# Token tower kernel, loop over batches: the residual behind GpSimd's other work, one batch's split and the own weights one step sooner, half of a key and value product ahead of its variance

### Which function is being tuned?

```python
h = take(emb, x) @ tok                                   # 8 x 256 tokens, 128 -> 256
n = layernorm(h)
q, k, v = split(relu(n @ attn_qkv.T), heads=32)          # linear attention, head size 8
vk = einsum('bnhe,bnhd->bhed', [v, 1], k)
nd = einsum('bhed,bnhd->bnhe', vk, q)
h1 = h + (nd[..., :8] / (nd[..., 8:] + 1e-15)) @ attn_proj.T + attn_bias
q, k, v = split(layernorm(h1) @ ffn_qkv, heads=16)       # softmax attention, head size 16
sim = mean over heads of cos(q, guide)                   # for every token of every batch
pos = (sim - min(sim)) / (max(sim) - min(sim)) > 0.9     # min and max over all tokens
a = softmax attention with keys of the token's own class (5 register tokens in both)
out = h1 + a @ ffn_proj + ffn_bias
```

### What was edited?

Four moves, and no operation is added or removed.

- GpSimd adds `b_ffn` to `h1` (`resid`) after the split of `fproj`, behind `add_guided_bias(6)`, no longer ahead of the split of the key weights.
- Step 1, batch 2's split: ScalarE's high part is put first in the step, and VectorE's low part ahead of the variances of batch 1.
- Step 1, the own weights: ScalarE's high parts of `tok` and `aproj_t` are put ahead of `save_mix(0)`, VectorE's low parts ahead of `mask_heads(1)`. Three small VectorE copies and a memset that stood behind them go to step 5.
- Step 1, TensorE: the key and value product of batch 1's first 128 tokens is put ahead of the variance product of batch 1.

```diff
--- before.py
+++ after.py
@@ -403,10 +403,6 @@
             gather(5)
             add_guided_bias(3)
 
-            pool.wait_ge(h1_ready, 1)
-            pool.wait_ge(bias_in, 32)
-            nc.gpsimd.tensor_tensor(resid[:, :, :], h1[:, :, :],
-                                    b_ffn[:, :].unsqueeze(1).to_broadcast([P, T, C]), ALU.add).then_inc(resid_ready, 1)
             second_of_keys()
             gather(6)
             add_guided_bias(4)
@@ -433,6 +429,10 @@
             pool.wait_ge(fproj_hi, 1)
             nc.gpsimd.tensor_tensor(w_fproj[1][:, :, :], fproj[:, :, :], w_fproj[0][:, :, :].bitcast(F32),
                                     ALU.subtract).then_inc(fproj_lo, 1)
+            pool.wait_ge(h1_ready, 1)
+            pool.wait_ge(bias_in, 32)
+            nc.gpsimd.tensor_tensor(resid[:, :, :], h1[:, :, :],
+                                    b_ffn[:, :].unsqueeze(1).to_broadcast([P, T, C]), ALU.add).then_inc(resid_ready, 1)
 
             pool.wait_ge(sim_ready, 1)
             nc.gpsimd.tensor_copy(sim3[:, :, :],
@@ -585,13 +585,16 @@
             for b in range(NB):
                 if b >= 2:
                     square(b - 2)
+                if b == 1:
+                    save_embeddings(b + 1)
                 if b <= 1:
                     root_of_variance(b)
                 if b == 1:
                     save_guided_part(b)
-                    save_embeddings(b + 1)
                 save_kv(b, 0)
                 save_kv(b, 1)
+                if b == 1:
+                    own_batch(b)
                 if b == 0:
                     guided_bias()
                     save_q(b)
@@ -608,8 +611,6 @@
                                              bias=eps_t[:, 0:1]).then_inc(ln2_root, 1)
                 if b:
                     save_q(b)
-                if b == 1:
-                    own_batch(b)
                 if 1 <= b < NB - 2:
                     save_embeddings(b + 2)
                 if b >= 4:
@@ -890,6 +891,7 @@
                     dve.wait_ge(own_hi, 2)
                     nc.vector.tensor_tensor(w_aproj[1][:, :, :], aproj_t[:, :, :], w_aproj[0][:, :, :].bitcast(F32),
                                             ALU.subtract).then_inc(own_lo, 1)
+                if b == 5:
                     dve.wait_ge(const_pool, 9 + GH)
                     nc.vector.tensor_copy(ident_bf[:, :], ident[:, :])
                     nc.vector.memset(cls_off[:, 0:3:2, :], 0.0)
@@ -921,12 +923,12 @@
                 if b >= 2:
                     save_guided(b - 2)
                 if b == 1:
+                    second_of_embeddings(b + 1)
                     variances(b)
                 if b >= 1:
                     denominators(b - 1)
                 if b == 1:
                     scales(b)
-                    second_of_embeddings(b + 1)
                 if b == 0:
                     variances(b)
                     scales(b)
@@ -943,7 +945,7 @@
                     norms(b - 2)
                 if b == 2:
                     own_statistics()
-                elif b != 1:
+                else:
                     own_batch(b)
                 if b == 0:
                     repeat_bias()
@@ -954,7 +956,7 @@
                     second_of_gq_mix()
                 if b >= 1:
                     second_of_mix(b - 1)
-                    if b in (1, 2):
+                    if b == 2:
                         own_batch(b)
                     if b + 1 < NB:
                         scales(b + 1)
@@ -1338,8 +1340,9 @@
                 nd_product(b - 1)
                 if b == 1:
                     turn_embeddings(b + 1)
+                kv_product(b, 0)
+                if b == 1:
                     variance_product(b)
-                kv_product(b, 0)
                 kv_product(b, 1)
                 if b + 1 < NB:
                     variance_product(b + 1)
```

### What did one profiled run look like?

One profiled execution on the slowest core, in us unless ns is written; L12 is line 12 of the kernel. 1 busy time (PEld: TensorE's weight loads), 2 busy tenths in 40 slices (PEclk: granted clock), 3 DMA queues, 4 the chain that ended last, 5 costly groups with the idle time before them and its releaser, 6 DMA issues.

```text
span 117.8 us, 2582 instructions; the slowest of 8 cores (115.0 to 117.8 us)
## 1 busy us (share of the span) xinstructions
PE 107.6 (91%) x949; PEld 81.2 (69%) x951; DVE 84.9 (72%) x287; ACT 58.9 (50%) x125; POOL 40.5 (34%) x66
## 2 busy tenths in 40 slices
PE   4999989869999789999899999899799999999971
PEld 1475767748998678989898999796653345434640
DVE  4436834377829999999569798989847679927852
ACT  3123063176327858798098576722641015897210
POOL 2787760048800893457161752300000201100000
PEclk9999999999999999999999999999999679999997
DMA  2793887001110001006104343000000000000002
GB/s 50 177 276 99 131 198 241 0 3 31 36 28 0 0 3 53 0 22 135 26 22 110 96 96 83 1 0 0 0 6 6 4 0 3 7 1 0 0 3 89
DMA packets 7432, 6.00 MB, mean 51 GB/s; under 512 B 1023, under 2 KB 6908, under 8 KB 7420
## 3 DMA queue, kind: packets, MB, share of 16 engines
q1 hardware_dynamic: 6634, 4.66, 16.1%
q0 software_dynamic: 512, 1.05, 3.9%
q10 hardware_dynamic: 274, 0.13, 0.4%
HBM read 3.94 MB, written 0.26 MB: 36 GB/s over the span
## 4 chain that ended last, share of the span: by engine, by line
PE 64%; DVE 26%; issue 4%; ACT 3%; POOLq 0%; POOL 0%; DVEq 0%
PE ps L1133 7%; PE ps L1237 6%; PE ps L1169 5%; PE ps L1161 5%; PE ps L1204 4%; PE ps L1457 4%; DVE mx L1049 3%; PE ps L1446 3%; PE ps L1176 3%; PE ps L1301 3%; DVE var_terms L790 2%; PE ps L1332 2%; PE ps L1480 2%; PE ps L1212 2%; PE ps L1466 2%
## 5 line engine op out<-in xcount | busy, mean ns | idle before, releaser
L339 POOL DMA_INDIRECT emb<-in_embeddings,ids x16 | 15.6, 973 | 5.0 <-issue 2.6
L383 POOL TENSOR_TENSOR gq_part<-gq_part,gq_bias 128x544 f32<-128x544 f32 x6 | 8.3, 1386 | 16.7 <-ACT gq_part L515 16.6
L1133 PE MATMUL ps<-warm 128*128 128x512 bf16 x29 | 11.9, 481 | 1.7 <-DVE warm L681 1.5
L522 ACT ACTIVATE kv<-ps,rs 128x512 f32<-128x512 f32 x16 | 10.4, 682 | 3.1 <-PE ps L1169 2.8
L1049 DVE TENSOR_REDUCE mx<-ps 128x2 f32<-128x512 f32 x16 | 10.4, 686 | 1.7 <-PE ps L1419 1.1
L659 ACT ACTIVATE ex<-ps 128x522 f32<-128x522 f32 x16 | 9.0, 603 | 1.8 <-PE ps L1446 1.7
L1204 PE MATMUL ps<-vk,q_t 128*128 128x144 f32 x64 | 9.2, 286 | 0.0
L1204 PEld LDWEIGHTS ps<-vk,q_t 128*128 128x128 f32 x64 | 8.4, 190 | 0.1
L1169 PE MATMUL ps<-qkv_emb_hi,emb_t_hi 128*128 128x512 f32 x16 | 7.0, 435 | 0.0
L501 ACT ACTIVATE gq_sq<-gq 128x512 f32<-128x512 f32 x7 | 4.4, 626 | 5.1 <-DVE gq L783 5.0
L1161 PE MATMUL ps<-gq_gram_hi,emb_t_hi 128*128 128x400 f32 (+1 forms) x16 | 5.4, 339 | 1.3 <-DVE emb_t_lo L738 1.0
(11 more groups left out here) (272 smaller groups left out, 304.7 us busy)
## 6 DMA issues: line engine op xcount, KB each, us to landing
aqkv<-in_attn_qkv_t SPq DMA_DIRECT2D x3, 256.0 KB, 5.2
q_st<-qk_parts SPq DMA_DIRECT2D x12, 64.0 KB
k_st<-qk_parts SPq DMA_DIRECT2D x12, 64.0 KB
fkv<-in_ffn_qkv SPq DMA_DIRECT2D x1, 512.0 KB, 6.6
aproj_b<-in_attn_proj_bias SPq DMA_DIRECT2D x1, 257.0 KB, 7.1
fq<-in_ffn_qkv SPq DMA_DIRECT2D x1, 256.0 KB, 6.9
emb<-in_embeddings,ids POOLq DMA_INDIRECT x16, 3.4
aproj_t<-in_attn_proj_t SPq DMA_DIRECT2D x1, 256.0 KB, 5.1
```

Of the source, the lines that this page charges most:

```text
L339: nc.gpsimd.indirect_dma_start(out=emb[:, n, :], out_offset=None, in_=embeddings, in_offset=bass.IndirectOffsetOnAxis(ap=ids[:, n:n + 1].b ...
L383: nc.gpsimd.tensor_tensor(gq_part[:, b % 3, :, :], gq_part[:, b % 3, :, :], gq_bias[:, :].unsqueeze(1).to_broadcast([P, T, GW]), ALU.add). ...
L522: nc.scalar.activation(kv[:, t, :, :, 0:QP].rearrange("p k j c -> p (k j) c"), ps[:, BK + t, :].rearrange("p (k c) -> p k c", c=QP), ACT.R ...
L1133: mm(ps[:, bank, :], warm[:, 0:P], warm[:, :], start=True, stop=True)
```

### How long did it take before?

| | us |
|---|---|
| time, median of 3 runs (lowest to highest) | 118.97 (118.71 to 119.28) |
| time of the profiled execution | 119.56 |
| its span on the slowest core (all cores 115.0 to 117.8) | 117.8 |
| TensorE matmuls busy | 107.6 (91%) |
| VectorE busy | 84.9 (72%) |
| ScalarE busy | 58.9 (50%) |
| GpSimd busy | 40.5 (34%) |
| chain that ended last: TensorE, VectorE, issue, ScalarE | 64%, 26%, 4%, 3% |

### What happened to the run time?

The kernel now needs 1.1% less time.

| | before | after |
|---|---|---|
| time, median (lowest to highest), 5 executions of each | 119.19 us (118.71 to 119.48) | 117.72 us (117.62 to 118.34) |
| ratio after to before, 95% interval | | 0.9889 (0.9868 to 0.9911) |
| time of the profiled execution | 119.56 us | 117.62 us |
| its span on the slowest core | 117.8 us | 115.9 us |

The kernel became 1.1% faster, 1.3 us by the ratio (1.1 to 1.6 us by its interval).

The account below looks back on a forecast made before the run. TensorE hardly rests in the loop, so shortening its waits moves the rest forward: 1.0 (residual) + 0.35 (step 1) - 0.2 (losses) = 1.15 us, giving 117.8 us, between 117.0 and 118.7.

Parts of the forecast that it names:

- The residual: Step 2: moving GpSimd's `resid` from beside VectorE's `xn2` passes, which took 1.72 us, was counted as a gain of 1.0 us.
- the next `eps_sd`: Step 2: it took 0.74 us beside GpSimd's split of the keys, 0.15 in step 1; sooner `xn2` puts it ahead.
- The doubt that `xn2` is slow by itself: Part of the strongest opposite case, with step 1's gain lost and late `resid` delaying similarities: 119.3 us; no separate chance.
- both engines read the tile `h1`: Rival in the other-addition experiment, not the main prediction: `xn2` stays at 0.74 us, step 2 at 7.8; no chance given.
- a wait of 0.4 us: Step 1: variance product 2 starts 0.3 to 0.4 us earlier, which already holds the wait the moved product fills.
- `gq_part` 0.35 us later: Step 1: variance product 2 needs `gq_part` saved, some 0.35 us later as batch 1's variance stands behind a product.
- TensorE didn't wait for them: Step 1: the own weights move into idle time on ScalarE and VectorE and gain nothing.
- The losses: Small copies in step 5 and `resid` beside VectorE's work of step 7, together counted as 0.2 us.
- the small copies in step 5: Step 5: they put 0.3 us ahead of a low part of `mix` that had 0.2 us to spare.
- the residual beside VectorE's work in step 7: Step 7: moved `resid` runs beside VectorE's work, part of the 0.2 us of losses.

### Why the prediction's total was right, and two of its terms were not

**The main cause.** GpSimd's residual addition ran beside the two VectorE passes that normalise the core's own batch (`xn2`), and TensorE waited for these. With the addition moved alone the passes took 0.74 us instead of 1.72 and step 2 of the loop (from one batch's `nd` product on TensorE to the next one's) fell from 8.80 to 7.82 us; with it put back into the changed kernel step 2 was at 8.79 us again. The second cause is step 1, 0.78 us shorter (0.56 us on the die that sets the time, on whose four cores VectorE stands idle for over a microsecond in that step, before and after), and 0.25 us went back in step 5.

**The residual: right, in mechanism and size.** The prediction read from the overlap of the two rows that the engines hold each other up, and counted 1.0 us; it was 0.98 us. All of it is the shorter `xn2`; the 0.1 us in it that the prediction put on the next `eps_sd` isn't seen as a gain of its own. The doubt that `xn2` is slow by itself, and the possible other reason that both engines read the tile `h1`, are settled: an unrelated addition in the same place brought the 8.8 us back. How the hold-up works is seen in the records: of the two passes before the first took 0.41 us and the second 1.39 us, ending 0.15 us after GpSimd's addition did. The Trainium skill, "SBUF — State Buffer", section "Who interferes with whom", says that VectorE and GpSimd share one pair of ports, that a VectorE pass with two SBUF inputs contends with a GpSimd pass that reads SBUF, that one in a mode that takes both ports contends with GpSimd too, with `tensor_scalar`, the operation of `xn2`, among those that can enter such a mode, and that the other "fully blocks". The traces agree: the blocked VectorE passes ended 0.04 us (`eps_sd`, two columns), 0.15 us (`xn2`) and 0.29 us (the low part of `tok`) behind GpSimd's addition. In which mode `xn2` ran no trace shows. A reduction over `gq_sq` that ran wholly beside GpSimd's split of the keys took 0.67 us, as it does alone; the same section says that on this chip reductions don't contend.

**Step 1: the size was missed by half, and a step of the reasoning failed.** The prediction gave step 1 0.35 us: batch 2's split, with the moved key and value half filling a wait of 0.4 us. It took the own weights to be worth nothing, as TensorE hadn't waited for them. Step 1 gave 0.78 us, and 0.56 us on the die with the standstill, and on either die most of it hangs on the own weights. Four points:

- The moved half product gains nothing. With TensorE's old order put back into the changed kernel step 1 was 0.08 us shorter still (12.32 us). The variance product of batch 2 is released by `gq_part`, which follows that of batch 1; the half product only turned two waits (0.4 and 0.3 us) into one of 1.0 us. The prediction saw this chain, but expected `gq_part` 0.35 us later; it came 0.1 us later (4.65 to 4.74 us after the first `nd` product).
- "TensorE didn't wait for them" was true of the core that the prediction read and false of the die that sets the time: on cores 0 to 3 of the kernel before, where VectorE stands still in step 1, TensorE waited 0.4 us for the low part of `aproj_t`. There batch 2's split alone gave 0.03 us, and the own weights 0.61.
- On the other die the low part was ready only 0.16 us before TensorE came to it. Batch 2's split alone brought the variance product forward by 0.67 us, yet the step by only 0.13 us: once the rest of the step moved up, the low part of `tok` started inside GpSimd's addition of the guided bias, took 1.29 us instead of 0.60, and TensorE waited 0.52 us for the own weights.
- Making the own weights earlier puts them ahead of that addition, where the same pass takes 0.42 us. On this die that lets the split's gain through: 0.73 us of the step hang on it. Both this and the 0.61 us are differences between kernels that differ in more than the own weights, with the other parts measured and taken off; a kernel with the own weights alone moved wasn't run.

**The losses: right in kind.** The prediction put 0.2 us on the small copies in step 5 and on the residual beside VectorE's work in step 7. The copies cost 0.25 us, the late residual nothing: step 7 took 6.05 us in every kernel, with or without it. With the copies back in step 1 step 5 was at 7.06 us again and step 1 no longer. The copies put the low part of `mix` 0.28 us back against 0.2 us to spare, as forecast; that would be 0.1 us, and the rest is that the last group of products behind it took 0.61 us instead of 0.50.

**The sum.** 1.0 + 0.35 - 0.2 = 1.15 us was forecast, and 0.98 + 0.78 - 0.25 = 1.51 us is what an undisturbed core gained. On the die in which VectorE and ScalarE stand still in step 1, where as a rule the slowest core lies, it is 0.98 + 0.56 - 0.25 = 1.29 us, and the ratio gives 1.3 (1.1 to 1.6) us. So the forecast of 117.8 us against 117.7 owes some of its closeness to luck: step 1 was too small by 0.43 us, and the standstill, which the forecast didn't have, hid 0.22 us of that.

### What carries over to other kernels?

A wait that isn't there in the trace may be there once the work ahead of it is sped up, or on another core: before calling a moved piece worthless, look for its wait on a core of each die, place it on the shortened timeline and look at what then runs beside it. A GpSimd addition can cost the critical path time when a VectorE pass of the kinds seen here (two inputs from SBUF, or an SBUF tile with scalars) that something waits for falls on it; an addition whose result is needed over 70 us later doesn't belong beside the pass that TensorE waits for. And measure a step-wise kernel by its steps on cores of the same kind: 0.08 us could be read that way, where the time of the whole kernel scattered by 0.7 us.

### What did the runs show of the hardware?

In every profiled execution one die, all four cores, showed a standstill in step 1 that the other didn't have. VectorE's masking of `vk` and ScalarE's `q_t` start within 0.1 us of each other, after VectorE had been idle for 1.3 to 2.4 us and ScalarE for 0.6 to 1.7, where the other die shows at most 0.3 us for VectorE. In the changed kernel their inputs had been there for over a microsecond. Core 5:

```profile
27.01 0.68 DVE L892 TENSOR_TENSOR w_aproj_lo<-aproj_t,w_aproj_hi 128x512 fp32r<-128x512 f32 x1
...
27.47 0.28 PE L1178 MATMUL ps<-emb_t_lo,qkv_emb_hi 128*128 128x256 f32 x1
...
29.20 0.42 DVE L811 TENSOR_TENSOR vk<-ps,blk 128x256 f32<-128x256 f32 x1 [1.50 <-remote]
29.27 0.60 ACT L528 ACTIVATE q_t<-ps 128x512 f32<-128x512 f32 x1 [1.49 <-PE ps L1178]
```

The die with it has step 1 longer by 0.6 us before and 0.8 us after, and step 4 by 0.4 us in both. `vk` starts there 9.1 to 9.4 us after the first `nd` product in seven of the eight kernels, whatever was moved ahead of it, and after 9.3 to 9.8 us in the one with another addition. The standstill lay on cores 0 to 3 in the profiles of the kernel before and of all six experiments, and on cores 4 to 7 in that of the changed kernel; experiments that differ from the changed kernel in a few lines had it on cores 0 to 3, so nothing here ties the die to the change. What releases the engines isn't named by the records and stays open. The 0.8 us of step 1 are as much as all that this change gained there.
